# An adaptive-norm layer with linear attention and routed low-rank experts: five small reorderings

**Profile.** One profiled execution on the slowest core, in us unless ns is written; L12 is line 12 of the kernel. 1 busy time (PEld: TensorE's weight loads), 2 busy tenths in 40 slices (PEclk: granted clock), 3 DMA queues, 4 the chain that ended last, 5 costly groups with the idle time before them and its releaser, 6 DMA issues.

```text
span 167.9 us, 2538 instructions
## 1 busy us (share of the span) xinstructions
PE 158.8 (95%) x848; PEld 126.7 (75%) x848; DVE 115.8 (69%) x270; ACT 89.3 (53%) x190; POOL 111.7 (67%) x135
## 2 busy tenths in 40 slices
PE   6789999999999799999999999989999999999992
PEld 2355588878487486688488898978988989899982
DVE  3756587594839973977066796986776567767763
ACT  3214676898968675965204963352543516337520
POOL 2677889969952999999993298969253382538000
PEclk9999999999999999999999999999999999999999
DMA  5899999999999999463002950000101010000105
GB/s 171 275 377 407 417 424 407 297 215 207 211 213 205 304 241 366 155 213 127 4 4 66 422 203 6 0 0 2 66 15 49 0 62 4 29 34 0 62 4 187
DMA packets 7812, 27.08 MB, mean 161 GB/s; under 512 B 1628, under 2 KB 1904, under 8 KB 5880
## 3 DMA queue, kind: packets, MB, share of 16 engines
q1 hardware_dynamic: 6648, 20.63, 32.6%
q0 software_dynamic: 864, 6.29, 18.3%
q10 hardware_dynamic: 288, 0.01, 0.1%
HBM read 24.78 MB, written 2.14 MB: 160 GB/s over the span
## 4 chain that ended last, share of the span: by engine, by line
PE 65%; DVE 17%; DMA 8%; ACT 2%; issue 2%; POOL 2%; SPq 1%; DVEq 0%; ACTq 0%
PE bank L1218 22%; PE bank L1291 17%; DMA ring<-wq_dram 4%; DVE sig L939 4%; PE bank L1309 4%; PE bank L1307 4%; PE bank L1308 4%; PE bank L1270 3%; PE bank L1328 3%; DMA ring<-rscr 3%; PE bank L1232 2%; PE bank L1197 1%; DVE stat L815 1%; DVE x_sb L1031 1%; DVE bank L1029 1%
## 5 line engine op out<-in xcount | busy, mean ns | idle before, releaser
L1218 PE MATMUL bank<-HT,WQ 128*128 128x512 f32 x192 | 48.0, 398 | 0.9 <-POOL WQ L427 0.4
L1218 PEld LDWEIGHTS bank<-HT,WQ 128*128 128x128 f32 x192 | 35.0, 188 | 11.8 <-issue 3.7
L606 ACT ACTIVATE bank<-bank,mods 128x128 f32<-128x128 f32 (+1 forms) x39 | 17.0, 484 | 18.4 <-PE bank L1197 18.0
L1291 PE MATMUL bank<-MW_hi,ql 128*128 128x512 f32 x64 | 25.0, 391 | 0.0
L1307 PE MATMUL bank<-WQ,HT 128*128 128x328 f32 x64 | 21.2, 331 | 0.0
L1309 PE MATMUL bank<-WQ,HT 128*128 128x328 f32 x64 | 20.0, 313 | 0.0
L909 DVE SCALAR_TENSOR_TENSOR sig<-bank,bqs,et 128x512 f32<-128x512 f32 x16 | 11.9, 747 | 11.4 <-ACT et L651 11.2
L649 ACT ACTIVATE et<-bank,bqs 128x512 f32<-128x512 f32 x16 | 10.9, 684 | 8.4 <-PE bank L1218 8.1
L400 POOL TENSOR_SCALAR rs<-mv 128x1 f32<-128x1 f32 (+2 forms) x11 | 2.3, 210 | 19.3 <-DVE mv L817 19.1
L1308 PE MATMUL bank<-HT 128*128 128x328 f32 x48 | 15.0, 312 | 0.0
L624 ACT ACTIVATE hn<-x_sb,rs 128x512 f32<-128x512 f32 x8 | 6.5, 814 | 15.2 <-POOL rs L407 15.2
(11 more groups left out here) (173 smaller groups left out, 374.2 us busy)
## 6 DMA issues: line engine op xcount, KB each, us to landing
wosum<-wo_dram POOLq DMA_DIRECT2D x6, 1024.0 KB, 10.0
ring<-wmod_dram SPq DMA_DIRECT2D x4, 1024.0 KB, 11.4
x_sb<-x_dram SPq DMA_DIRECT2D x8, 256.0 KB, 7.4
ring<-wmod_dram SPq DMA_DIRECT2D x4, 512.0 KB, 8.6
wosum<-wo_dram SPq DMA_DIRECT2D x2, 1024.0 KB, 11.6
ring<-rscr SPq DMA_DIRECT2D x2, 1024.0 KB, 5.6
out_dram<-x_sb SPq DMA_DIRECT2D x7, 256.0 KB, 2.0
ring<-fw_dram SPq DMA_DIRECT2D x2, 655.0 KB, 8.4
```

The source lines that it names most:

```text
L606: return act.activation(dst, src, ACT.Identity, bias=shift, scale=scale)
L1218: ins = pe.matmul(q_bank(u)[:, :], WQ[:, w, h, k, :], HT[:, b, half, k, :], start=(half == 0 and k == 0 and w == 0), stop=(half == 1 and k ...
L1291: ins = pe.matmul(o_bank(t)[:, :], lhs, MW[w][:, h, :], start=(h == 0 and a == 0 and w == 0), stop=(h == HEADS - 1 and a == 1))
```

**Timings so far.**

- median of 3 runs: 170.41 us (170.34 to 170.65)
- profiled execution, its own time: 169.77 us
- its span in the trace: 167.9 us
- TensorE matmul busy: 158.8 us (95%)
- VectorE busy: 115.8 us (69%)
- GpSimd busy: 111.7 us (67%)
- ScalarE busy: 89.3 us (53%)
- chain that ended last: TensorE 65%, VectorE 17%, DMA 8%

**Computes.**

```python
mod = (silu(c) @ wmod).reshape(2, 6, 1, 512)
sa, ca, ga, sb, cb, gb = (mod[:, i] for i in range(6))
ga = sign(ga) * maximum(abs(ga), 0.25)      # gb alike; sign(0) = 1
h = layernorm(x) * (1 + ca) + sa            # x: 2 x 512 x 512
q = (h @ Wq.T + bq)                         # only 8 of the 32 heads of 128 are used
sig_q = elu(q) + 1
out = (sig_q @ M) / (sig_q @ z + 1e-6)      # each head repeated 4 times
x = x + ga * (out @ Wo.T)
h = layernorm(x) * (1 + cb) + sb
base = h @ base_W.T + base_b
probs = softmax(h @ router_W.T + router_b)  # 15 routes
w = weights of the 8 experts, from the 8 largest probs
x = x + gb * (base + 2 * ((h @ A) * w) @ B) # rank 16, 8 experts
```

**Patch.**

1. The inverse deviations of tiles 0 to 2 are computed together, then that of tile 3 (before: 0 and 1, then 2 and 3). TensorE transposes tile 2 ahead of the first modulation piece.
2. `gate_cols(0)` moves on VectorE from ahead of unit 11's combine to behind unit 12's; `gate_transpose(0)` on TensorE from behind unit 11's products to behind unit 12's; ScalarE's row copy from unit 12 to 13.
3. The first split of transposed routing weights goes ahead of the norm's statistics on VectorE, and ahead of the second norm's tile 2 on ScalarE.
4. At the end, the low-rank product of tile 6 goes ahead of tile 7's last products, one of whose four steps comes after the last transpose.
5. Tile 6's gate: ScalarE copies the result out of PSUM and GpSimd multiplies, in place of VectorE. VectorE gates the second half of tile 5 behind the last split.

```diff
@@ sync @@
+                elif t == TILES - 2:
+                    sp.wait_ge(gated_out, 1)
...
-                sp.wait_ge(out_ready, 2 * (TPB - 1) + half + 1)
+                sp.wait_ge(out_ready, 2 * (TPB - 2) + half + 1)
@@ gpsimd @@
-                pool.wait_ge(rstd_ready, min(t // 2 + 1, 3))
+                pool.wait_ge(rstd_ready, 3)
...
-            rstd(0, 0, 0, 2)
-            rstd(1, 0, 2, TPB)
+            rstd(0, 0, 0, 3)
+            rstd(1, 0, 3, TPB)
...
+            pool.wait_ge(raw_out, 2)
+            pool.wait_ge(hw_ready, TILES)
+            pool.tensor_tensor(x_sb[:, TILES - 2, :], et[:, 1, :], gates[:, 1, 1, :], ALU.mult).then_inc(gated_out, 1)
@@ scalar @@
+            def ffn_copy(t):
+
+                act.wait_ge(l_done, t + 1)
+                act.wait_ge(res_ready, TPB)
+                for half, cols in enumerate((slice(0, FH), slice(FH, HID))):
+                    act.activation(et[:, 1, cols], ffn_bank(t)[half][:, 0:cols.stop - cols.start],
+                                   ACT.Copy).then_inc(raw_out, 1)
...
-                if u == 12:
+                if u == 13:
                     gate_row(0)
...
+                if s == 3:
+                    hw_hi(0)
                 if s >= 1:
                     ln2_tile(s - 1)
...
-                if s >= 3:
+                if s >= 4:
                     hw_hi(s - 3)
...
             hw_hi(TILES - 3)
+            hw_hi(TILES - 2)
             route_exp(TILES - 1)
-            hw_hi(TILES - 2)
+            ffn_copy(TILES - 2)
             hw_hi(TILES - 1)
@@ vector @@
-                dve.wait_ge(rstd_ready, min(t // 2 + 1, 3))
+                dve.wait_ge(rstd_ready, 1 if t < 3 else 2 if t == 3 else 3)
...
-                if u == 11:
-                    gate_cols(0)
...
                 sig_q(u)
+                if u == 12:
+                    gate_cols(0)
...
                 attn_out(s)
+                if s == 3:
+                    hw_lo(0)
                 stats(TILES + s, 1, s)
...
-                if s >= 3:
+                if s >= 4:
                     hw_lo(s - 3)
...
             route_max(TILES - 1)
+            hw_lo(TILES - 2)
             route_weights(TILES - 1)
-            hw_lo(TILES - 2)
-            ffn_out(TILES - 3)
+            ffn_out(TILES - 3, (0,))
             hw_lo(TILES - 1)
-            ffn_out(TILES - 2)
+            ffn_out(TILES - 3, (1,))
             ffn_out(TILES - 1)
@@ tensor @@
             ln1_transpose(1)
+            ln1_transpose(2)
             piece_transpose(0)
-            ln1_transpose(2)
             ln1_transpose(3)
...
-                if u == 11:
+                if u == 12:
                     gate_transpose(0)
...
             ffn(TILES - 1, 1)
+            hw_transpose(TILES - 2)
             lora(TILES - 3)
-            hw_transpose(TILES - 2)
-            ffn(TILES - 1, 0)
+            lora(TILES - 2)
+            ffn(TILES - 1, 0, range(KC - 1))
             hw_transpose(TILES - 1)
-            lora(TILES - 2)
+            ffn(TILES - 1, 0, range(KC - 1, KC))
             lora(TILES - 1)
```

More of the change, by code:

```diff
@@ L244, in build @@
         tail_in, pre_mul, pre_ready = sem("tail_in"), sem("pre_mul"), sem("pre_ready")
+        raw_out, gated_out = sem("raw_out"), sem("gated_out")
         block = ctx.enter_context(nc.Block())
@@ L1061, in hw_lo, with ffn_out @@
                 dve.tensor_tensor(hwT[:, t % 2, 1, :], ps_mod[:, 0:P], hwT[:, t % 2, 0, :].bitcast(F32), ALU.subtract).then_inc(hwl_ready, 1)
-            def ffn_out(t):
+            def ffn_out(t, halves=(0, 1)):
                 b = t // TPB
@@ L1073, in ffn_out @@
                     dve.wait_ge(pre_mul, t - TPB + 1)
-                for half, cols in enumerate((slice(0, FH), slice(FH, HID))):
+                for half in halves:
+                    cols = (slice(0, FH), slice(FH, HID))[half]
                     n = cols.stop - cols.start
@@ L1294, in project, with ffn @@
                     ins.then_inc(o_done, 1)
-            def ffn(t, half):
+            def ffn(t, half, ks=range(KC)):
                 if half == 1:
@@ L1305, in ffn @@
                 pe.wait_ge(bias_set, 2 * t + 2 - half)
-                for k in range(KC):
+                for k in ks:
                     pe.matmul(dst, h2[:, t % 2, 0, k, :], fhi[:, k, cols], start=False, stop=False, skip_group_check=True)
@@ L1310, in ffn @@
                                     skip_group_check=True)
-                ins.then_inc(fr_done if half else f_done, 1)
+                if ks[-1] == KC - 1:
+                    ins.then_inc(fr_done if half else f_done, 1)
             def hw_transpose(t):
```

**Estimate beforehand.** The prediction took TensorE to set the pace in the query stage's second half (about 57 to 85 us). Sum: 170.41 + 2.0 (gate columns) - 0.5 (low-rank product) + 0.1 (end) - 0.2 (start) = 171.8 us, range 170.9 to 172.7.

**Effect.** Run time went up by 2.4%.

The changed kernel took 174.26 us (median of 4 runs, 173.68 to 174.59) against 170.38 us for the kernel before (4 runs): a ratio of 1.0235, with a 95% interval of 1.0185 to 1.0285. It is slower by 3.9 us, outside the forecast range of 170.9 to 172.7 us. The profiled execution took 174.36 us with a span of 172.6 us, 4.7 us longer than the span before, so the two traces differ by a little more than the medians do.

A forecast was written before the change was run, and what follows sets the result against it.

The forecast's parts named there:

- the largest term: Gate columns in the query stage: transpose waits on TensorE behind unit 12's products, unit 13 starts about 2.0 us later.
- the two spreads: TensorE operations between the gate transpose, forecast near 61.7 to 62.5 us, and unit 13's start, forecast near 62.4.
- ScalarE's first step: Query stage, unit 12: forecast to come 2.9 us after the start of the unit's products.
- The columns: Gate columns on VectorE behind unit 12's combine: forecast to take 0.6 to 1.3 us before the transpose.
- The first low-rank product: On TensorE: its 0.50 us wait for a split behind the norm's statistics goes; 0.6 us gained before a deduction.
- a slow restart: TensorE after the wait before the first low-rank product: goes with that wait, both together 0.6 us gained.
- GpSimd's later splits: GpSimd's query splits start later with the first split ahead: perhaps 0.1 us off the low-rank product's gain.
- A gain of 0.2 us at the start: VectorE's 0.59 us wait for the third tile's deviation goes, but weights and modulation pieces follow closely: 0.2 us gained.
- A loss of 0.1 us at the end: Last transpose, two copies, last product and gate still run in series, with as much TensorE work ahead: 0.1 us lost.

**Why the prediction was right and where it was wrong.**

The main cause of the measured outcome is the new place of the gate transpose. On TensorE it stands right behind unit 12's products, and it needs columns that VectorE makes only after the exp and the combine of that same unit. TensorE waited 4.71 us there and then ran most of the next unit at half its clock, in 4.40 us instead of 2.90. With the gate columns, their transpose and row copy moved alone the kernel took 174.96 us against 169.52 for the kernel before; with them put back and all the rest of the change kept, 169.65; with only the transpose moved one unit later on TensorE, 169.94.

**Right: the way and the mechanism of the wait.** The prediction said that this wait is the largest term, that it carries to the end because TensorE has no idle time behind it, and that the kernel gets slower. The distance between the traces was 5.0 us at the first fold and 4.6 at the last gate.

**Wrong: the size of the wait.** The prediction let the transpose wait from about 58.8 to between 61.7 and 62.5 us, which is 2.9 to 3.7 us; the wait was 4.71. It let unit 13 start at 62.4 us, 2.0 later than before; it started at 63.92, 3.5 later, although the combine of unit 10 had come 0.3 us earlier. Its own figures with the two spreads (0.47 us) give 62.2 to 63.0, so 62.4 was near their lower end. Two steps of the chain of handovers were too short. From the start of unit 12's products to ScalarE's first step the prediction took 2.9 us; it was 3.82 (55.64 to 59.46), since ScalarE had two copies of the Wo sums, the weights that the folds use, ahead of it in its list, and these waited for a DMA until 58.40. In the kernel before they lay in the shadow of products that came later. TensorE's work came 1.55 us earlier, and that landing did not (it was at 57.86 before). The columns, counted at 0.6 to 1.3 us, took 1.71 (61.49 to 63.20) for three operations on 8 elements a partition.

Of these two the columns weigh more. With the transpose moved one unit later ScalarE's step came 0.88 us earlier than in the changed kernel, and with 20 unread products in the place of the wait 0.50 earlier (58.96 us), yet the columns took 2.32 and 1.95 us there and the transpose started at 62.99 in both, only 0.27 earlier. In all these traces those of the three operations that took 0.5 us or more ended within 0.03 us of a GpSimd operation beside them. So the prediction's step from the combine to the end of the columns had no fixed length: it ended when GpSimd's work did. That GpSimd is the cause is argued from these ends, as no run took its work away.

**Wrong: a cost left out.** The prediction took unit 13's products at their old length. After the wait the granted clock was 0.50, and they took 1.5 us more. With 20 unread products in the place of the wait the clock stayed at 1.00, unit 13 took 2.89 us and the kernel 172.72 us, 3.2 us above the kernel before on that chip (ratio 1.0167). That is close to what the forecast would have been with the right wait alone, its 1.4 us and 1.5 more. The Trainium skill, TensorE: Matmul & The Clock Gate, in the section on what is actually happening, says that a gate sets the array's clock by how busy TensorE has been recently; this run agrees with it.

**The first low-rank product.** Forecast: 0.6 us gained, 0.5 for the wait and 0.1 for a slow restart, from the split ahead of the statistics, less 0.1 for GpSimd's later splits. The wait of 0.50 us went, and the six products behind it took 0.76 us in the chain of waits, not 1.02. That makes 0.76 us, and by as much the stretch from tile 1's to tile 4's projection got shorter: 20.18 us (96.39 to 116.57) against 20.94 (91.36 to 112.30), and 20.18 again with the gate columns put back. The sign was right and the size a little too small. What the forecast did not see is another limit, ahead of this: with the gate columns put back TensorE led by 0.58 us at the first fold and by nothing at tile 1's projection, since GpSimd's low parts ended last from 69 to 90 us.

**The start and the end.** A gain of 0.2 us at the start was forecast; the combine of unit 10 came 0.31 us earlier (53.31 against 53.62). The traces don't settle its size: with the new start kept it came at 52.78 to 53.27 us in three other kernels, and with the old start and only the gate columns moved at 53.44. A loss of 0.1 us at the end was forecast; from tile 4's projection to the last gate the changed kernel took 0.37 us longer (52.73 against 52.36), and with the gate columns put back 0.20 longer (52.56). The signs agree, and the sizes are small. Everything but the gate columns together comes to a ratio of 1.0008 (0.9968 to 1.0048), so nothing of it can be told in the time.

**The sum.** The forecast was 2.0 - 0.5 + 0.1 - 0.2 = +1.4 us. In the traces it is +3.5 at unit 13's start (the start's gain in it), +1.5 for the clock, -0.8 from the first fold up to tile 4's projection and +0.4 at the end: +4.6 of the 4.7 us between the spans.

**What to carry to other kernels.**

When an operation is put behind another in an engine's list, write down what it waits for; if that is a result of the very group ahead of it, the engine stops for the whole round trip through the others, and each engine on the way may have a DMA wait of its own ahead of its step. Price such a stop as the wait and the half-speed stretch behind it; keep it short or put a whole unit of work between (here, with the transpose one unit later, the ratio to the kernel before fell from 1.0235 to 1.001, with an interval of 0.9963 to 1.0058). Look also at what runs on GpSimd beside small VectorE operations of that round trip before their length is taken from another place in the trace. And when a move frees one engine, look at the next one that has no slack: here GpSimd used up a lead of 0.58 us.

**What the runs showed of the hardware that was not expected.**

- **The clock can fall behind the wait or in it.** In the changed kernel the granted clock read 1.00 over the 4.71 us wait, was at 0.50 from 63.8 us on, and back at 1.00 from 67.2 us on, after about 4 us of work. With the gate columns moved alone it fell in the wait: 1.00 up to 61.5 us and 0.50 from 62.0 on, while TensorE stood still until 63.39, and it was not back before 68.4. The slow unit took 4.40 us in the first and 4.79 in the second, so the same stop has no fixed price. After a wait of 1.28 us in the run with the transpose one unit later it did not fall.
- **Tiny VectorE operations end with the GpSimd operation beside them.** In the changed kernel the two-input step on 8 elements took 0.54 us, from 62.46 to 63.00, and GpSimd's copy ran from 62.37 to 62.98; the step ahead of it took 0.94 us and ended at 62.43, with GpSimd's subtractions ending at 62.40. The third step, for the most part between two GpSimd operations, took 0.17. With the transpose one unit later the second step took 1.20 us, up to 62.36, with the subtractions ending at 62.33, and the third took 0.54, up to 62.93, with the copy ending at 62.92. The kernel before has it too: its 0.92 us step ended at 55.41 and GpSimd's copy at 55.39, so the upper figure for the columns in the prediction, 1.3 us, came from such a row too. The Trainium skill, SBUF — State Buffer, in the section on SBUF's two separate sides, calls the port pair of VectorE and GpSimd "an exclusive lock" that an operation holds for the whole instruction; the ends of these rows agree with that. No run took GpSimd's work away, so that it is the cause is argued and not shown.
